# One pool of PSUM banks, a deeper order of units, and indirect DMAs given out in pairs

## The diff under test

All eight PSUM banks form one pool, given out in the order of PLAN to the fill whose bank is read soonest; the banks HA, HB, Y and TX and their semaphores are gone. A unit's X step comes two units ahead instead of one, its DN step five slots after UP instead of three. The buffers of rows, weights, transposed rows and gelu outputs grow by one each (to 4, 4, 3, 3). GROUP falls from 4 to 2, and each pair of indirect DMAs waits for the first or the second half of a named unit's UP. PAUSE grows from 20 to 26 slots, and the small steps around and after it come six slots later (the last ones eight).

```diff
+NI, NXB, NW, NH = 4, 3, 4, 3
...
-PAUSE_AT, PAUSE = 62, 20
-
-
-GROUP = 4
+PAUSE_AT, PAUSE = 62, 26
+
+
+
+GROUP = 2
 PACE = {("sc", 0, 0): range(0, 8), ("sc", 0, 1): range(12, 20), ("ga", 0, 0): range(36, 44), ("ga", 0, 1): range(58, 62),
         ("sc", 1, 0): range(62, 69), ("sc", 1, 1): range(87, 94), ("ga", 1, 0): range(96, 104), ("ga", 1, 1): range(120, 124)}
 
...
-    gate(0, 120)
-    feed(0, 129)
-    prepare(1, 0, 136)
-    mix(1, [128, 134, 140, 146])
-    scan(1, 159)
-    gate(1, 172)
-    feed(1, 181)
-    prepare(1, 1, 188)
-    for t, s in enumerate([238, 243, 248, 253]):
+    mix(0, [82, 88, 94, 100])
+    scan(0, 113)
+    gate(0, 126)
+    feed(0, 135)
+    prepare(1, 0, 142)
+    mix(1, [134, 140, 146, 152])
+    scan(1, 165)
+    gate(1, 178)
+    feed(1, 187)
+    prepare(1, 1, 194)
+    for t, s in enumerate([246, 251, 256, 261]):
         put(s, "CB", 1, t)
         put(s + 2, "OUT", t)
     return aux
 
...
 def plan():
 
     aux = aux_order()
-    tick = {2 * u.m + (PAUSE if u.m >= PAUSE_AT else 0): u for u in UNIT}
-    steps = []
-    for s in range(min(min(aux), 0), max(max(aux), max(tick)) + 4):
+    tick = TICK
+    steps = [("ROW",)]
+    for s in range(min(min(aux), 0), max(max(aux), max(tick)) + 6):
         if s in tick:
             u = tick[s]
-            after = [("X", u.m + 1)] if u.m + 1 < len(UNIT) and UNIT[u.m + 1].routed else []
-            entry = bool(after) and not u.routed
-            steps += [("UP", u.m)] + after if entry else after + [("UP", u.m)]
+            if entry(u.m + 1):
+                steps += [("UP", u.m), ("X", u.m + 1), ("X", u.m + 2)]
+            else:
+                if u.routed and u.m + 2 < len(UNIT) and UNIT[u.m + 2].routed:
+                    steps.append(("X", u.m + 2))
+                steps.append(("UP", u.m))
         steps += aux.get(s, [])
-        if s - 3 in tick:
-            steps.append(("DN", tick[s - 3].m))
+        if s - 5 in tick:
+            steps.append(("DN", tick[s - 5].m))
     for k in range(HALF_T, 2 * HALF_T):
...
 
-FILLS = {"PT": 1, "GT": 1, "CN": 1, "WT": 1, "PW": 1, "T": 1, "WV": 2, "BM": 1, "SW": 1, "CMM": 1, "OW": 1, "T2": 1,
-         "FF1": 2, "FF2": 1}
-FILL = {}
-for step in PLAN:
-    for part in range(FILLS.get(step[0], 0)):
-        FILL[step + (part,)] = (len(FILL) % 4, len(FILL) // 4)
+BANKS = 8
+FILLS = {"ROW": ("ROW",), "X": ("X",), "UP": ("UP", "UP"), "DN": ("DN",), "PT": ("PTC",), "GT": ("R1",), "CN": ("R2",), "WT": ("WT",), "PW": ("PW",), "T": ("HT",),
+         "WV": ("X1", "VZ"), "BM": ("UE",), "SW": ("SD",), "CMM": ("GM",), "OW": ("RD",), "T2": ("HT2",),
+         "FF1": ("GE", "GE"), "FF2": ("XD",)}
+
+
+def banks():
+
+    at = {step: n for n, step in enumerate(PLAN)}
+    read, count, out = [-1] * BANKS, [0] * BANKS, {}
+    for n, step in enumerate(PLAN):
+        for part, reader in enumerate(FILLS.get(step[0], ())):
+            b = min(range(BANKS), key=lambda b: read[b])
+            assert read[b] <= n
+            out[step + (part,)] = (b, count[b])
+            read[b], count[b] = at[(reader,) + step[1:]] + part / 2, count[b] + 1
+    return out
+
+
+FILL = banks()
 
...
-        w1r = sb("w1r", [P, 3, HID])
-        hf = sb("hf", [P, 2, HC, 2 * P])
-        xin = sb("xin", [P, 3, 2, D])
-        xb = sb("xb", [P, 2, 2 * P])
+        w1r = sb("w1r", [P, NW, HID])
+        hf = sb("hf", [P, NH, HC, 2 * P])
+        xin = sb("xin", [P, NI, 2, D])
+        xb = sb("xb", [P, NXB, 2 * P])
         yo = sb("yo", [P, 3, 2, D])
...
-        HA, HB, Y, TX = (ctx.enter_context(nc.psum_tensor(n, [P, TW], F32)) for n in ("HA", "HB", "Y", "TX"))
-        Z = [ctx.enter_context(nc.psum_tensor(f"Z{b}", [P, TW], F32)) for b in range(4)]
+        Z = [ctx.enter_context(nc.psum_tensor(f"Z{b}", [P, TW], F32)) for b in range(BANKS)]
 
...
-                since(sp, s_tx, u.r - 2)
-                sp.dma_start(xin[:, u.r % 3, 0:u.nb],
+                if u.r >= NI:
+                    filled(sp, "X", ROUTED[u.r - NI].m, 0)
+                sp.dma_start(xin[:, u.r % NI, 0:u.nb],
                              xs_dram[u.h][u.row:u.row + u.w, :].rearrange("(s p) d -> p s d", p=P)
-                             ).then_inc(s_in[u.r % 3], 16)
+                             ).then_inc(s_in[u.r % NI], 16)
...
-                if u.r >= 3:
-                    sp.wait_ge(s_up, 2 * ROUTED[u.r - 3].m + 2)
-                sp.dma_start(w1r[:, u.r % 3], W[:, e, 0]).then_inc(s_w1[u.r % 3], 16)
+                if u.r >= NW:
+                    filled(sp, "UP", ROUTED[u.r - NW].m, 1)
+                sp.dma_start(w1r[:, u.r % NW], W[:, e, 0]).then_inc(s_w1[u.r % NW], 16)
+
+            def lead(u):
+
+                first = u.m
+                while first and UNIT[first - 1].routed:
+                    first -= 1
+                return max(u.m - 3, first - 1)
...
-                    while taken < len(ROUTED) and ROUTED[taken].m <= m + 2:
+                    while taken < len(ROUTED) and ROUTED[taken].m <= m + 3:
                         w1_in(ROUTED[taken])
                         taken += 1
-                    while given < len(ROUTED) and ROUTED[given].m <= m + 3:
+                    while given < len(ROUTED) and lead(ROUTED[given]) <= m:
                         rows_in(ROUTED[given])
                         given += 1
...
             def pace(run, n):
 
                 units = PACE[run]
-                if n % GROUP == 0 and n // GROUP < len(units):
-                    since(pool, s_up, 2 * units[n // GROUP] + 1)
+                if n % GROUP == 0 and n // (2 * GROUP) < len(units):
+                    filled(pool, "UP", units[n // (2 * GROUP)], n // GROUP % 2)
...
                 if first_routed(u):
                     act.wait_ge(s_eid, 2 * u.f + u.h + 1)
                 e = act.value_load(eid[0:1, 2 * u.f + u.h, u.q:u.q + 1], min_val=0, max_val=E) if u.routed else None
                 for c in range(HC):
                     if c % 2 == 0:
-                        act.wait_ge(s_up, 2 * u.m + c // 2 + 1)
+                        filled(act, "UP", u.m, c // 2)
                     bias = colv[:, bass.ds(e * HC + (cols["b1"] + c), 1)] if u.routed else col("b1", c)
                     o = (c % 2) * 2 * P
-                    ins = nc.scalar.activation(hf[:, u.m % 2, c, 0:u.w], (HA, HB)[c // 2][:, o:o + u.w], ACT.Gelu,
-                                               bias=bias)
+                    ins = nc.scalar.activation(hf[:, u.m % NH, c, 0:u.w], bank("UP", u.m, c // 2)[:, o:o + u.w],
+                                               ACT.Gelu, bias=bias)
                     if c % 2:
-                        ins.then_inc(s_gelu, 1)
+                        ins.then_inc(free("UP", u.m, c // 2), 1)
...
                     if c % 2 == 0:
-                        since(pe, s_gelu, 2 * (u.m - 1) + c // 2 + 1)
+                        reserve(pe, "UP", u.m, c // 2)
                     o = (c % 2) * 2 * P
-                    ins = MM((HA, HB)[c // 2][:, o:o + u.w], w[:, c * P:(c + 1) * P], xt, start=True, stop=True)
+                    ins = MM(bank("UP", u.m, c // 2)[:, o:o + u.w], w[:, c * P:(c + 1) * P], xt, start=True, stop=True)
                     if c % 2:
-                        ins.then_inc(s_up, 1)
+                        ins.then_inc(full("UP", u.m, c // 2), 1)
...
-                pe.wait_ge(s_gelu, 2 * u.m + 2)
-                since(pe, s_ev, u.m)
+                emptied(pe, "UP", u.m, 0)
+                emptied(pe, "UP", u.m, 1)
+                reserve(pe, "DN", u.m, 0)
                 for s in range(u.nb):
                     for c in range(HC):
-                        ins = MM(Y[:, s * P:(s + 1) * P], hf[:, u.m % 2, c, s * P:(s + 1) * P],
+                        ins = MM(bank("DN", u.m, 0)[:, s * P:(s + 1) * P], hf[:, u.m % NH, c, s * P:(s + 1) * P],
                                  W[:, e, 1, c * P:(c + 1) * P], start=c == 0, stop=c == HC - 1)
-                ins.then_inc(s_y, 1)
+                ins.then_inc(full("DN", u.m, 0), 1)
```

More of the change, by code:

```diff
@@ L156, in aux_order @@
         put(32 + 2 * l, "PW", l)
-    mix(0, [76, 82, 88, 94])
-    scan(0, 107)
-    gate(0, 120)
-    feed(0, 129)
-    prepare(1, 0, 136)
-    mix(1, [128, 134, 140, 146])
-    scan(1, 159)
-    gate(1, 172)
-    feed(1, 181)
-    prepare(1, 1, 188)
-    for t, s in enumerate([238, 243, 248, 253]):
+    mix(0, [82, 88, 94, 100])
[9 more added lines that the diff above has]
+    for t, s in enumerate([246, 251, 256, 261]):
         put(s, "CB", 1, t)
@@ L170, in aux_order, with entry @@
     return aux
+TICK = {2 * u.m + (PAUSE if u.m >= PAUSE_AT else 0): u for u in UNIT}
+def entry(m):
+    return m < len(UNIT) and UNIT[m].routed and not UNIT[m - 1].routed
 def plan():
     aux = aux_order()
-    tick = {2 * u.m + (PAUSE if u.m >= PAUSE_AT else 0): u for u in UNIT}
-    steps = []
-    for s in range(min(min(aux), 0), max(max(aux), max(tick)) + 4):
+    tick = TICK
+    steps = [("ROW",)]
```

(76 more changed lines are left out.)

## What the kernel has to compute

```python
x = x + 0.5 * moe(layernorm(x))
x = x + attn(layernorm(x))
x = x + 0.5 * moe(layernorm(x))

def moe(xf):                                   # 4096 x 128
    logits = xf @ gate_w + gate_b              # 8 experts
    top_w, top_i = top_k(logits, 2)
    gw = softmax(top_w)
    out = sum over the two e of a token: gw * (gelu(xf @ w1[e] + b1[e]) @ w2[e] + b2[e])
    return out + gelu(xf @ ws1 + bs1) @ ws2 + bs2          # hidden size 512

def attn(x):
    h = layernorm(x) * ln1_g + ln1_b
    xc = silu(depthwise_conv1d(h @ w1_w.T + w1_b, conv_w))
    x_ssm = ssm(xc, A, Bm, Cm)                 # h = h A^T + x B^T over 512 steps, y = h C^T
    v = silu(h @ v1_w.T + v1_b)
    x = (x_ssm * v) @ w2_w.T + w2_b + x
    h = layernorm(x) * ln2_g + ln2_b
    return gelu(h @ ff1_w.T + ff1_b) @ ff2_w.T + ff2_b + x
```

## Where the time went without the edit

| | before |
|---|---|
| median of 3 runs | 893.42 us (889.83 to 897.6) |
| profiled execution, its time / its span | 898.66 us / 896.9 us |
| mean granted clock of TensorE, share of full speed | 0.851 |
| PE busy | 627.6 us (70%) |
| VectorE / ScalarE / GpSimd busy | 263.0 / 332.8 / 263.1 us |
| chain that ended last: PE, "issue", "another core or an unknown queue" | 37%, 31%, 9% |

### One profiled run, no edit

The page is one execution under the profiler, slowest core; times in us unless marked ns, Lnnn a source line. Parts: engine busy times, 40 slices in busy tenths (PEclk is TensorE's granted clock), DMA queues, the critical chain, the costliest instruction groups (busy, mean ns, idle before and its releaser), DMA issues.

```text
span 896.9 us, 12500 instructions
## 1 busy us (share of the span) xinstructions
PE 627.6 (70%) x3579; PEld 531.3 (59%) x3579; DVE 263.0 (29%) x982; ACT 332.8 (37%) x835; POOL 263.1 (29%) x291
## 2 busy tenths in 40 slices
PE   2748678899577898757498238999875147797860
PEld 1637577798466676534277127677775136696850
DVE  2621500011346532164947001251405000022113
ACT  4224243555244553116555113246432113353410
POOL 2255146200553001622003750000002736302264
PEclk9969899999888999768779759999967659998965
DMA  9911114345332231100000122221211134344213
GB/s 295 300 42 36 64 58 156 123 130 163 108 106 84 74 113 36 48 18 21 0 1 19 50 87 79 79 80 60 75 44 39 51 106 113 114 147 141 66 46 83
DMA packets 82001, 77.48 MB, mean 86 GB/s; under 512 B 10144, under 2 KB 64016, under 8 KB 81936
## 3 DMA queue, kind: packets, MB, share of 16 engines
q1 hardware_dynamic: 73384, 59.86, 20.8%
q0 software_dynamic: 8192, 16.79, 6.5%
q10 hardware_dynamic: 360, 0.03, 0.0%
HBM read 26.71 MB, written 25.82 MB: 59 GB/s over the span
## 4 chain that ended last, share of the span: by engine, by line
PE 37%; issue 31%; another core or an unknown queue 9%; DVE 9%; ACT 5%; POOL 3%; DMA 3%; SPq 1%; DVEq 1%; ACTq 0%; POOLq 0%
PE Y L1005 16%; PE HA L991 6%; PE HB L991 5%; POOL G L547 3%; ACT hf L596 2%; DMA xin<-sorted_x_dram 2%; PE TX L973 2%; PE Z L1034 1%; ACT XN L604 1%; PE Z L1101 1%; DVE x_tok L868 1%; PE Z L1013 1%; DVE yo L746 1%; PE Z L1139 1%
## 5 line engine op out<-in xcount | busy, mean ns | idle before, releaser
L1005 PE MATMUL Y<-W,hf 128*128 (+1 forms) x1760 | 258.9, 307 | 69.0 <-DVE yo L746 38.4
L1005 PEld LDWEIGHTS Y<-W,hf 128*128 128x128 f32 x1760 | 245.2, 219 | 96.1 <-issue 91.2
L532 POOL DMA_INDIRECT sorted_x_dram<-XN,posI x128 | 124.4, 972 | 329.0 <-DVE posI L838 156.4
L547 POOL DMA_INDIRECT G<-sorted_y_dram,posI x128 | 121.8, 952 | 249.7 <-DMA sorted_y_dram<-yo 98.8
L596 ACT ACTIVATE hf<-HA,colv 128x256 f32<-128x256 f32 (+1 forms) x248 | 98.2, 447 | 176.2 <-PE HA L991 106.1
L746 DVE TENSOR_TENSOR yo<-Y,b2bc 128x256 f32<-128x256 f32 (+1 forms) x92 | 35.4, 384 | 314.2 <-PE Y L1005 209.1
L582 ACT ACTIVATE xb<-TX 128x256 f32<-128x256 f32 (+1 forms) x92 | 32.5, 353 | 237.0 <-PE TX L973 154.7
L596 ACT ACTIVATE hf<-HB,colv 128x256 f32<-128x256 f32 (+1 forms) x248 | 98.3, 450 | 24.7 <-issue 7.5
L991 PE MATMUL HA<-xb,w1r 128*128 128x256 f32 (+1 forms) x368 | 88.8, 367 | 9.5 <-ACT hf L596 7.2
L991 PE MATMUL HB<-xb,w1r 128*128 128x256 f32 (+1 forms) x368 | 85.2, 355 | 1.6 <-ACT hf L596 1.6
L973 PE MATMUL TX<-ident,xin 128*128 128x128 f32 x156 | 35.5, 297 | 65.2 <-DMA xin<-sorted_x_dram 64.8
(11 more groups left out here) (160 smaller groups left out, 554.2 us busy)
## 6 DMA issues: line engine op xcount, KB each, us to landing
w1r<-W SPq DMA_DIRECT2D x92, 256.0 KB
xin<-sorted_x_dram SPq DMA_DIRECT2D x64, 128.0 KB
sorted_y_dram<-yo SPq DMA_DIRECT2D x64, 128.0 KB
sorted_x_dram<-gel SPq DMA_DIRECT2D x2, 2496.0 KB, 11.1
W<-in_L_ffn_w_dram SPq DMA_DIRECT2D x16, 256.0 KB, 6.1
x_tok<-in_L_attn_x_dram SPq DMA_DIRECT2D x8, 256.0 KB, 5.7
sorted_x_dram<-XN,posI POOLq DMA_INDIRECT x128
G<-sorted_y_dram,posI POOLq DMA_INDIRECT x128
```

The source lines that it names most:

```text
L532: pool.indirect_dma_start(xs_dram[h][:, :], rows_of(k, i), XN[:, i, :], None).then_inc(s_sc[h], 16)
L547: pool.indirect_dma_start(G[:, j % 3, k, s, :], None, ys_dram[h][:, :], rows_of(k, HALF_S * h + SUB * t + s)).then_inc(s_ga[t], 16)
L1005: ins = MM(Y[:, s * P:(s + 1) * P], hf[:, u.m % 2, c, s * P:(s + 1) * P], W[:, e, 1, c * P:(c + 1) * P], start=c == 0, stop=c == HC - 1)
```

## Timing with the edit

The edit cost 5.9% of the run time.

| | before | after |
|---|---|---|
| median | 894.29 us | 946.19 us |
| lowest to highest of 10 runs | 888.77 to 897.6 us | 939.73 to 950.35 us |
| ratio, with its 95% interval | | 1.0588 (1.0553 to 1.0623) |
| span of the profiled execution | 896.9 us | 951.4 us |
| mean granted clock of TensorE | 0.851 | 0.824 |

The kernel is 52 us slower, where 862 us were forecast. Both run 12500 instructions and move 77.48 MB. In the kernel after, the product with w2 is L1033 (L1005 before), the UP step L1018 (L991), the turning of the rows L1000 (L973), the evacuation into yo L774 (L746), the row load L461 and the store of yo L469.

A forecast was written before the change was run, and what follows sets the result against it. The prediction took PE's waits for late answers, while GpSimd gives out indirect DMAs back to back, as what the change could shorten. It summed 893 - 42 + 9 = 860 us and predicted 862 us, between 835 and 900.

The forecast's parts named there:

- the waits for rows as 64.8 us that stay: PE's waits for scattered rows: 64.8 us, one of 32.3, set by GpSimd at about 1.25 us per indirect DMA, unchanged.
- One more unit of depth lets PE run on without an answer: Routed units beside indirect DMAs: PE runs about 3.7 us longer unanswered; half of some 85 us of waits goes, minus 42.
- unnamed waits: Waits in PE's chain that the profile page leaves unnamed: 9% of the chain, about 85 us.
- Pairs halve the burst: GpSimd's indirect DMAs beside routed units: pairs instead of fours halve the burst PE must outlast; part of minus 42 us.
- its way to the other side: GpSimd's pacing fails or pairs wait on late answers, leaving only the longer pause: about 905 us; slower overall given 0.14.
- The longer pause: Main units pause 26 slots instead of 20: six slots give 18 us, about half returned by the routed stretch before; plus 9.
- the prediction's first term: Routed units beside indirect DMAs: half of some 85 us of PE's waits for late answers taken away, minus 42 us.

The follow-up runs named there:

- run 12500: Not a follow-up run: the words say that the kernel before and the kernel after each execute 12500 instructions.

## Review

### Why the prediction was wrong

**The main cause, which the prediction didn't have.** The forecast was 862 us (835 to 900), and the kernel took 946.19, 5.88% more than before. The work is cut into units of 256 or 128 rows. There are four routed runs of 23 units each, the first two back to back, whose rows SyncE loads from DRAM and PE turns (transposes) before it multiplies them; shared units, which need no such load, run between them. The change turns a unit's rows two units ahead instead of one, but SyncE still gives out their load three units ahead, and behind a store that waits for an evacuation. That leaves the load one unit of PE's work to land where it had two. PE now waited for rows 37 times and 149.8 us, where it had waited 7 times and 64.8 us. In the first routed run, over the 19 units from its fifth on, I matched each load with the turning of its rows in the timelines: the median from one to the other was 5.28 us before and 2.68 us after. With the loads given out one unit earlier and all else of the change kept, the kernel took 888.98 us, 1.0024 of the kernel before (0.9991 to 1.0058). With the rows turned one unit ahead again and all else kept, it took 887.58 us, 1.0025 (0.999 to 1.0061). The loads of the kernel before given out one unit later, and nothing else changed, made it 3.8% slower (920.36 us). The same median was 5.53, 5.43 and 2.50 us in these three. So 5.6 of the 5.9 points hang on this distance; in the kernel before it is worth less, perhaps because PE waits at the w2 step there too, which no run tells apart.

The diff showed it: the list of steps had "X, u.m + 2" and the sync engine's rule had "u.m - 3". The prediction counted one more unit of depth and never asked at which point of the list the load of a unit's rows is given out. It counted the waits for rows as 64.8 us that stay, set by the scatter. That was the step that failed. The two long ones, at the entries of the third and fourth routed run, did stay and grew a little (29.8 and 32.3 us before, 31.0 and 39.3 after, and 30.9 and 38.7 with early loads, so that isn't the distance). But some ten new ones came inside each of the first, second and fourth run.

The Trainium skill, in "DMA: Bandwidth & Descriptors", section "Anatomy of one DMA — SWDGE (gpsimd) path", gives a DMA about 2.0 us that don't depend on its size, and 436 GB/s for the rest, in a fit for DMAs given out by GpSimd. Worked out from that figure, as an estimate, a load of 128 KB takes 2.3 us. The loads here are given out by SyncE, and the trace of after agrees in the order of size only: of the 19 loads above (12 of 128 KB, 7 of 64 KB), the ten that PE waited for were turned 1.27 to 3.69 us after they were given out. The same page, in "Rules for kernel authors", says to issue a DMA early and wait for it late. The kernels above put a number on it: one unit less of that lead cost 5.6% here, and 3.8% in the kernel before.

**"One more unit of depth lets PE run on without an answer", minus 42 us: right as a mechanism, its term far too large.** The 42 us were half of some 85 us of unnamed waits, and the half was judged, not read from a row. The wait of the w2 step for its bank, 38.4 us before, is gone. What that brings is seen with the distance of the loads restored (early loads, the moved slots kept). From the turning of a run's first rows to the last evacuation, the first two routed runs together and the last one, of before and then with early loads:

```profile
115.70:352.00 236.30, 193.57 (x1217) 168.67 (x1216) 63.54 (x210) 111.91 (x300) 66.42 (x68) 0.93 0.35 108
730.50:841.40 110.90, 91.30 (x577) 84.60 (x578) 18.10 (x57) 44.46 (x119) 30.31 (x32) 0.90 0.43 129
...
105.50:337.70 232.20, 199.56 (x1233) 170.76 (x1232) 61.25 (x208) 111.57 (x304) 66.22 (x68) 0.93 0.35 108
730.70:834.30 103.60, 92.98 (x593) 85.97 (x594) 18.16 (x58) 44.50 (x123) 30.22 (x32) 0.90 0.43 129
```

These stretches are 4.1 and 7.3 us shorter, 11 us of the 42 forecast. A further 10.2 us had been gained ahead of the first routed run, whose first rows were turned at 105.5 us instead of 115.7, and 9.0 us between the pause and the turning of the third run's first rows. Shared units run in both places, and the forecast had looked for the gain among routed ones. From there to the fourth run's first rows nothing was gained (202.7 us beside 201.6). Part of all this isn't the change's: the execution of before that was traced took 898.66 us, 12 us over the median that stands beside the early loads. In the kernel after, the same two stretches took 275.7 and 124.9 us: there the gain was more than spent on the waits for rows.

**"Pairs halve the burst": wrong.** In the trace after, no burst is of two; they are of 4 to 32 DMAs. A pair takes GpSimd 2.5 us, and by then the other half of the unit, whose answer it should wait for, has been given. With the indirect DMAs waiting in fours again, and nothing else changed, the kernel took 941.77 us, 1.061 (1.0532 to 1.0688), the same as with pairs. The prediction had named bursts that stay long as its way to the other side, at 905 us; it happened, but wasn't what made the kernel slow.

**The longer pause, plus 9 us: about right in size.** Its two parts (18 us for six slots, of which half comes back before the pause) weren't measured apart. With early loads, taking the moved slots back as well (the pause of 20 slots and the small steps where they were) brought the time from 1.0024 to 0.989 of before, 1.3% or about 12 us. With late loads the same edit brought 0.4%, within the noise. From the last evacuation of the second routed run to the first one behind the pause, before took 116.3 us, the kernel with early loads 138.7 us, and with the old slots too 130.2 us. So in these traces 8.5 us of the stretch are the slots' and 13.9 us, for which the prediction had no term, belong to the rest of the change. What goes with those in the kernel after is one long burst of GpSimd:

```profile
412.62 0.94 POOL L571 DMA_INDIRECT G<-sorted_y_dram,posI  x1 [0.31 <-issue]
...
418.02 0.42 DVE L781 SCALAR_TENSOR_TENSOR x_tok<-Z,x_tok 128x256 f32<-128x256 f32 x1 [17.77 <-remote]
...
419.09 1.21 PE L1144 MATMUL Z<-bw,ones 1*128 1x512 f32 x1 [13.93 <-DVE gm L964]
```

The first line is the last of 24 gathers without a pause, from 383.9 us, where the kernel before made two bursts of 12. The reading is this: the w2 step comes two slots later, so the rows of the routed run are stored later, the gathers start later, and the units that should pace them are done. VectorE stood for 17.77 us, and PE for 13.93 us behind it. That this burst costs the 13.9 us is argued from the trace and wasn't run by itself.

**The sum.** Early loads and old slots together are the change as the prediction pictured it. They took 877.6 us beside 887.02, 0.989 (0.9831 to 0.9948): 9.4 us faster, where the prediction's first term was 42. Between the traces of the two (898.66 and 874.33 us) the stretch around the pause is 13.9 us longer and all the rest 38.2 us shorter. But the one execution was 11.6 us over its median beside the other kernel, and the other 3.3 us under its own. So some 15 of the 38.2 us aren't the change's, and how the rest divides between the depth, the pool and the loads stays open.

### What to carry to other kernels

When a step that uses a transfer moves forward in a fixed order, move the transfer with it: count, in units of the busiest engine's work, from the last thing that the issuing queue must wait for before it gives out the load to the instruction that uses it, and compare that with what a load takes to land. A further buffer doesn't lengthen this distance when nothing waits for the buffer. A pacing wait does nothing where what it waits for is finished by the time that the paced work has taken; look for the bursts in the trace before and ask which of them a finer pace would cut.

### What the runs showed of the hardware that was not expected

While GpSimd gives out indirect DMAs back to back (one every 1.25 us), ScalarE and VectorE start late on results that PE has long finished, as "remote" waits, and both at once: at 258.02 and 258.09 us in the kernel after, some 2.3 us after a burst of 8 had ended at 255.8. The product that VectorE then took had left PE by 248.2. In the burst of 24, VectorE did get on at 394.69 and 399.56 us and then not until 418.02, 4.5 us after its end. So the answers aren't held for the whole of every burst. No run took the indirect DMAs away, so what holds them stays open.

A stretch that grew by waits was also one at a lower clock: the second routed run had a granted clock of 0.90 before (219 to 352 us, 103.95 us of PE busy), 0.85 in the kernel after (232 to 382 us, 110.61 us), and 0.91 with early loads (210 to 338 us, 105.16 us), with nearly the same instructions. In the kernel after PE was busy 6.7 us longer than before for that work, so the waits there cost somewhat more than their own length. It is no rule for a whole kernel: with early loads the traced execution had a clock of 0.835 and took 889.01 us, and before had 0.851 and 898.66 us. There the clock was lower around the pause (0.72 from 337.7 to 476.4 us, 0.77 before from 352.0 to 468.3).
